# A spectrum laid out in pairs of images for the block products of a Fourier mixer

**Trace summary.** The page is one execution under the profiler, slowest core; times in us unless marked ns, Lnnn a source line. Parts: engine busy times, 40 slices in busy tenths (PEclk is TensorE's granted clock), DMA queues, the critical chain, the costliest instruction groups (busy, mean ns, idle before and its releaser), DMA issues. The chain is left out here.

```text
span 1134.6 us, 26019 instructions
## 1 busy us (share of the span) xinstructions
PE 1046.9 (92%) x9298; PEld 827.3 (73%) x9298; DVE 821.9 (72%) x2102; ACT 719.1 (63%) x1325; POOL 345.5 (30%) x365
## 2 busy tenths in 40 slices
PE   4579999996999999998899999999998899999998
PEld 2278888882888888887555755655655688889997
DVE  7555546545788878888597699699698776666665
ACT  4556556646667776666766666665644567666665
POOL 2060111212322222332267167166267111111110
PEclk9879999998899999999999999999998899999999
DMA  9688899957600000001000000000000011011111
GB/s 295 218 171 175 160 168 194 167 120 175 137 0 0 0 0 0 0 0 28 22 1 1 1 1 1 1 1 1 1 1 1 1 28 28 22 23 24 28 28 42
DMA packets 141386, 64.24 MB, mean 57 GB/s; under 512 B 116992, under 2 KB 136096, under 8 KB 141296
## 3 DMA queue, kind: packets, MB, share of 16 engines
q1 hardware_dynamic: 134344, 38.31, 17.6%
q0 software_dynamic: 4096, 11.39, 4.0%
q10 hardware_dynamic: 2864, 13.40, 3.3%
HBM read 44.21 MB, written 12.58 MB: 50 GB/s over the span
## 5 line engine op out<-in xcount | busy, mean ns | idle before, releaser
L1133 PE MATMUL L_conv_ps<-w2hl,L_conv_hhi 128*128 128x384 f32 x768 | 225.6, 362 | 0.0
L941 ACT ACTIVATE L_conv_hf<-L_conv_ps,L_conv_b 128x512 f32<-128x512 f32 x192 | 131.9, 687 | 138.3 <-PE L_conv_ps L1114 136.2
L1133 PE MATMUL L_conv_ps<-w2hl,L_conv_hlo 128*128 128x192 f32 x768 | 188.1, 252 | 0.0
L895 POOL TENSOR_TENSOR X<-X,L_conv_b 128x192 f32 (+1 forms) x128 | 74.0, 609 | 361.1 <-DVE L_conv_hlo L1015 331.5
L1250 POOL TENSOR_TENSOR sc_lo<-XS,sc_hi 128x512 fp32r<-128x512 f32 x96 | 142.4, 1498 | 112.5 <-ACT sc_hi L1326 112.5
L1015 DVE TENSOR_TENSOR L_conv_hlo<-L_conv_hf,L_conv_hhi 128x512 fp32r<-128x512 f32 x192 | 129.8, 691 | 57.2 <-ACT L_conv_hhi L950 56.0
L1133 PEld LDWEIGHTS L_conv_ps<-w2hl,L_conv_hlo 128*128 128x128 f32 x768 | 146.3, 191 | 0.1
L1133 PEld LDWEIGHTS L_conv_ps<-w2hl,L_conv_hhi 128*128 128x128 f32 x768 | 144.4, 188 | 0.1
L1326 ACT ACTIVATE sc_hi<-XS 128x512 fp32r<-128x512 f32 x144 | 87.4, 629 | 80.0 <-DVE XS L1391 27.5
L662 PE MATMUL psF<-spectrum,X 100*24 100x64 f32 x4352 | 128.4, 290 | 6.9 <-issue 3.9
L662 PEld LDWEIGHTS psF<-spectrum,X 100*24 100x24 f32 x4352 | 121.3, 121 | 16.5 <-issue 16.0
(11 more groups left out here) (157 smaller groups left out, 2156.8 us busy)
## 6 DMA issues: line engine op xcount, KB each, us to landing
X<-in_L_conv_w SPq DMA_DIRECT2D x136, 144.0 KB
rows_spectrum<-XS ACTq DMA_DIRECT2D x8, 768.0 KB, 4.8
d<-rows_spectrum ACTq DMA_DIRECT2D x8, 768.0 KB, 5.4
X<-in_x SPq DMA_DIRECT2D x32, 192.0 KB, 4.3
out<-X SPq DMA_DIRECT2D x60, 96.0 KB, 2.3
XS<-d POOLq DMA_DIRECT2D x48, 96.0 KB, 4.6
XS<-in_x POOLq DMA_DIRECT2D x4, 768.0 KB, 9.2
X<-in_x POOLq DMA_DIRECT2D x4, 768.0 KB, 15.7
```

The costliest lines, as they stand in the source:

```text
L895: nc.gpsimd.tensor_tensor(X[:, GT * i + k, :], X[:, GT * i + k, :], b2[:, :], ALU.add).then_inc(biased if XS is None else based, 1)
L941: nc.scalar.activation(hf[:, m % 3, :], ps[:, RB + m % 2, :], gelu, bias=b1[:, m:m + 1]).then_inc(act1, 1)
L1133: mm = pe.matmul(o, x, w, start=(m == 0 and n == 0), stop=(m == MT - 1 and n == 1), skip_group_check=True)
```

**Old kernel.**

| what | before |
|---|---|
| time, median of 3 runs | 1134.36 us (1134.22 to 1138.07) |
| span of the profiled execution (its own time; the runs are listed beside it: 1134.22, 1134.36, 1138.07) | 1134.6 us |
| TensorE busy | 1046.9 us (92%) |
| VectorE, ScalarE busy | 821.9 us (72%), 719.1 us (63%) |
| the products, first to last start | 70.4 to 255.3 us |
| TensorE busy in each 30 us from 60 to 240 us | 26.22, 28.67, 28.06, 29.86, 29.53, 29.74 us |
| granted clock in the same | 0.83, 0.94, 0.94, 1.00, 1.00, 1.00 |
| DMA share in the same | 0.90, 0.72, 0.91, 1.04, 0.98, 0.78 |

**Computes.**

```python
xn = _layernorm(x, norm1_w, norm1_b)
xf = jnp.fft.rfft2(xn.astype(jnp.float32), axes=(1, 2), norm='ortho')
xf = xf.reshape(B, h, w // 2 + 1, NB, BS)          # 8 blocks of 24 channels
o1 = jnp.einsum('bhwni,hwnio->bhwno', xf, w1c) + b1c   # complex, one 24x24 matrix per (h, w, block)
o1 = jax.lax.complex(jax.nn.relu(o1.real), jax.nn.relu(o1.imag))
xs = jnp.fft.irfft2(o1.reshape(B, h, w // 2 + 1, C), s=(h, w), axes=(1, 2), norm='ortho')
...
return xs + residual + mlp_out                      # norm, gelu MLP of 768
```

**Patch.** S keeps, for each part and channel block, [image][frequency] before, and [image pair][frequency][image of the pair] after. The spread writes through a rearranged view: 64 frequencies at a step of two words. The products read two adjacent words, then the next pair 128 words on; before, they read one word in every 64. The order of the products' columns is the same, and so are the number and size of all instructions.

```diff
-        S = [spectrum[k][0:HALF + NH, :].rearrange("p (a n b f) -> p a n b f", a=3, n=NH, b=B) for k in range(2)]
+        S = [spectrum[k][0:HALF + NH, :].rearrange("p (a n q f e) -> p a n q f e", a=3, n=NH, q=B // 2, e=2)
+             for k in range(2)]
...
-                v = ps[0:HALF, col_bank(u) + 1, :].rearrange("p (b r f) -> p r b f", b=B // 2, r=2)
+                v = ps[0:HALF, col_bank(u) + 1, :].rearrange("p (q e r f) -> p r q e f", q=B // 4, e=2, r=2)
...
-                        nc.scalar.activation(S[u % 2][0:HALF, part, n, B // 2:, cut], v[:, int(part != 1), :, cut], ACT.Copy,
-                                             scale=scale).then_inc(spread_a, 1)
+                        nc.scalar.activation(S[u % 2][0:HALF, part, n, B // 4:, cut, :].rearrange("p q f e -> p q e f"),
+                                             v[:, int(part != 1), :, :, cut], ACT.Copy, scale=scale).then_inc(spread_a, 1)
...
-                        nc.vector.tensor_scalar(S[u % 2][0:HALF, part, n, 0:B // 2, cut], v[:, int(part != 1), :, cut], scale,
-                                                None, ALU.mult).then_inc(spread_v, 1)
+                        nc.vector.tensor_scalar(S[u % 2][0:HALF, part, n, 0:B // 4, cut, :].rearrange("p q f e -> p q e f"),
+                                                v[:, int(part != 1), :, :, cut], scale, None, ALU.mult).then_inc(spread_v, 1)
...
-                                           S[u % 2][:, 1 - part:3 - part, :, :, k * H + h].rearrange("p a n b -> p (a n b)"),
+                                           S[u % 2][:, 1 - part:3 - part, :, :, k * H + h, :].rearrange("p a n q e -> p (a n q) e"),
```

More of the change, by code:

```diff
@@ L566, in spread @@
                     dve.wait_ge(mixed, STEP * (u - 1))
-                v = ps[0:HALF, col_bank(u), :].rearrange("p (b r f) -> p r b f", b=B // 2, r=2)
+                v = ps[0:HALF, col_bank(u), :].rearrange("p (q e r f) -> p r q e f", q=B // 4, e=2, r=2)
                 for cut, of in slots(u):
@@ L576, in spread @@
                     for n in range(NH):
-                        nc.vector.tensor_scalar(S[u][0:HALF, 1, n, :, 0], S[u][0:HALF, 1, n, :, 0], dc[:, u, n:n + 1],
+                        nc.vector.tensor_scalar(S[u][0:HALF, 1, n, :, 0, :], S[u][0:HALF, 1, n, :, 0, :], dc[:, u, n:n + 1],
                                                 None, ALU.add).then_inc(spread_v, 1)
```

**Outcome.** New time over old: 0.9965, so close to no change.

The changed kernel takes 1133.45 us (median of 20 runs, 1128.99 to 1138.74) against 1137.65 us for the kernel before in the same series (20 runs): ratio 0.9965, 95% interval 0.9954 to 0.9976. That is 0.35% faster, clear of noise and small. The profiled execution has a span of 1130.7 us, 3.9 less than before.

The account below looks back on a forecast made before the run. TensorE, almost without a gap, was taken to bound the mix, its products mainly by a cost per instruction with weight load. A likeliest relief of 3 us (0 to 12), nothing lost elsewhere, gave 1131 us, 8 times in 10 between 1117 and 1137.

Parts of the forecast that it names:

- what bounds the products: TensorE's mix products: instruction cost with weight load the larger bound; relieved reads give 0 to 2.8 ns a record, likeliest 3 us.
- the pace before wasn't set by the array's columns: Products in the mix: 46 records fall into a microsecond at granted clock 0.50 and 1.00, so columns don't set the pace.
- nothing lost elsewhere: Outside the product reads: the change was to cost no time, beside a gain of 0 to 12 us.
- if reading were the whole bound: Mix products: they fall further until DMA queues, busy 0.89, hold the unit; about 19 us, 1115 us; no separate chance.
- The way to slower: ScalarE's spread: writes cost 0.3 us more apiece, unit 12.1 us, kernel near 1151 us; chance 0.11 of over 0.5% slower.

**Why the prediction was right in its time and wrong in its mechanism.**

The prediction gave 1131 us, 1117 to 1137, with most weight on a difference within 0.5%; measured were 1133.45 us and a ratio of 0.9965. The number held, but two of its steps failed in opposite directions.

**The step that failed first: what bounds the products.** The prediction held a cost for each instruction and its weight load to be the larger bound on the 27.8 ns of a product record, left 0 to 2.8 ns for the reading of spread-out words, and took 3 us as likeliest. The reading was the bound. With the same instructions, in the same number, a record takes 18.3 ns where the stream is not cut and the granted clock is 1.00, and the products' busy time fell from 128.4 to 92.1 us. Changing the products' addresses alone, with the writes left as they were, gave 92.0 us; changing the writes alone left the record at 290 ns from start to end, as before. So the term was mis-sized by a factor of twelve: 36.3 us, not 3. The Trainium skill, in the page "SBUF — State Buffer" (section "Door 1: The DMA port swizzle"), says that SBUF has 16-byte lines, and that two hits in a line are needed to read at full bandwidth. These runs agree as far as they go: one word to a line was slow, two adjacent words were fast; whether four would be faster yet was not tried.

**What the prediction read rightly.** That the pace before wasn't set by the array's columns (46 records touch a microsecond at a granted clock of 0.50 and at 1.00) was true; the wrong conclusion was to give the rest to the instructions. With the reads relieved the clock does show: the first 250 records ran at (5.91 - 0.25) / 249 = 22.7 ns, in a stretch with a mean granted clock of 0.71. In its part at 0.50 (70.5 to 73.7 us) a record started every 26.5 ns, in its part at 1.00 (73.9 to 75.5 us) every 19.3, and in an uncut stretch later every 18.3. At 0.50, then, the new layout gains only 1.3 of the 27.8 ns.

**The step that failed second: "nothing lost elsewhere".** The prediction put everything lost elsewhere at nothing and gave no reason for it. What was lost is the main cause of the measured outcome, a gain of only 4.2 us: TensorE now consumes a block of 256 instructions in about 2.6 us, and while the weights fill the DMA queues the next block is often late. The idle time before the products rose from 6.9 to 33.9 us. That it is the blocks, and no data, is shown twice. Each of the 20 pauses ended 1.3 to 2.1 us after a 16 KB packet of instructions had ended, and with 128 instructions (64 matmul records and their weight loads) put in ahead of the stage the pauses moved by exactly 64 records. That the traffic makes most of the lateness is shown by leaving out 13 of the 17 loads of weights: with the new layout the idle time fell to 18.0 us and the kernel to 1109.26 us, while the old layout went only from 1138.72 to 1132.27 us. The old one rarely outran its blocks: it takes 3.6 us for one in the products, and in the new layout TensorE went on with a late block 3.0 to 3.4 us (once 3.9) after the start of the one before without the traffic, and 3.0 to 5.1 us after it with it. The layout is worth 23.0 us without that traffic and 4.2 us with it. The Trainium skill, in the page "Runtime: NRT & Kernel Launch" (section "Instruction fetch mechanics"), describes these blocks, 16 KiB or 256 instructions, fetched through a DMA queue of their own while the current one runs, and calls the cost of crossing an edge mostly hidden. On the size the trace agrees, with 37 packets for 9,437 matmul and weight-load records; on the cost the measurement decides, about 30 us in this stage.

**A smaller loss beside it.** Behind one of the pauses (1.71 us long) the granted clock fell to 0.50, and the 16 column transforms that followed took 3.65 us instead of 1.99. Not every pause did this: after one of 2.26 us they kept 1.99 us. Over the stage the transforms took 41.5 us where they had taken 35.9.

**The rivals in the prediction.** It said that if reading were the whole bound, the DMA queues would stop the gain at about 1115 us, on the ground of a busy share of 0.89. The way to slower, ScalarE's writes to every second word, was real and small: 44 ns a spread with the writes changed alone, and 71 ns in the changed kernel, where 300 were assumed. ScalarE's unit had 2.4 us to spare, and 12 spreads took 0.9 of it. With the writes changed alone no loss of time could be measured (ratio 1.0012, interval 0.9989 to 1.0035).

The time came out near the forecast by luck: an underrated gain (36.3 us for 3) met a loss that was not seen at all (27.0 us of idle time and 5.6 us of slower column transforms).

**What to carry to other kernels.**

A matmul whose moving operand picks one 4-byte word out of many may be bound by that read: if its pace is the same at both levels of the granted clock, as here, compare it with a layout of two adjacent words before giving the time to the instructions. An engine that runs unrolled code of very short instructions also needs its instructions in time. Cuts in a dense stream with "issue" as their end, 256 instructions apart, point to late blocks: look whether a packet of the instruction queue ends shortly before each of them does, and whether they move when instructions are put in ahead. Here less DMA traffic shortened them; fewer instructions were not tried. Before adding up a gain on the busiest engine, ask how fast it will then consume everything that it is fed, its own code included.

**What the hardware showed that was not expected.**

- In four column tiles, pairs of a 24-column weight load and a 64-column fp32 product record start every 18.3 ns at a granted clock of 1.00 and every 26.5 ns at 0.50. When each moving word lies 256 bytes from the next, it is 27.8 to 28.1 ns at either.
- Blocks of TensorE's instructions came late by up to 3.1 us while the weights streamed (DMA share 1.00 in that pause). With a share of 0.2 to 0.3 most pauses were 0.3 to 0.7 us, and they didn't vanish. TensorE went on 1.2 to 2.1 us after a block's packet had ended, in all three kernels where this was read off (the changed one, with four loads, and with instructions put in ahead).
- ScalarE's copy of 96x256 fp32 from PSUM took 496 ns when it wrote adjacent words, 540 when it wrote every second word, and 567 with the faster products beside it.
